# Expert rows gated and scattered onto x1, and a mixer front that loads x1 alone

## The edit

Every row that the experts gather now holds 256 channels, 48 weights and the 256 values of its sequence's gate, 560 floats; four DMAs of ScalarE's queue write the gate part in attention, where the zeroing of `acc` was. An expert's output is multiplied by weight and gate in one VectorE operation and scattered onto x1 itself. The weight buffers go from four to three. The mixer loads x1 alone; the shift of the norm is made on VectorE, and GpSimd's half product stands behind the rstd of the group that is two further on.

The diff, cut to its core: the removed lines of the mixer's front are in the listing above; of its queues the new parts follow whole.

```diff
-ROW = D + EX
+GATE = D + EX
+ROW = GATE + D
...
 # attention, ScalarE
-            nc.scalar.wait_ge(c.zeroed, 1)
             nc.scalar.wait_ge(x_loaded[1], 16)
-            nc.scalar.dma_start(acc.rearrange("(p n) d -> p n d", p=P), view(c.zero[:, :], [0, NT], [1, D])).then_inc(acc_cleared, 16)
+            for b in range(B):
+                gate = mod_dram[b, GB, :]
+                nc.scalar.dma_start(hrow[b * N:(b + 1) * N, GATE:ROW], bass.AP(gate.tensor, gate.offset, [[0, N], [1, D]])).then_inc(c.gates_spread, 16)
...
 # select, SyncE
-            nc.sync.dma_start(hrow.rearrange("(n p) d -> p n d", p=P)[:, :, D:ROW], w_tok[:, :, :]).then_inc(weights_stored, 16)
+            nc.sync.dma_start(hrow.rearrange("(n p) d -> p n d", p=P)[:, :, D:GATE], w_tok[:, :, :]).then_inc(weights_stored, 16)
...
 # experts
-NW, NX = 4, 6
+NW, NX = 3, 6
...
-            nc.gpsimd.wait_ge(c.acc_cleared, 16)
+            nc.gpsimd.wait_ge(c.gates_spread, 16 * B)
...
-                            out=acc, out_offset=bass.IndirectOffsetOnAxis(idx[:, g % 2, e % EG, t:t + 1], 0),
+                            out=x1_dram, out_offset=bass.IndirectOffsetOnAxis(idx[:, g % 2, e % EG, t:t + 1], 0),
...
-                        m = nc.vector.tensor_scalar(ye[:, t, :], ye[:, t, :], xg[:, e % NX, t, D + e:D + e + 1], None, ALU.mult)
+                        m = nc.vector.scalar_tensor_tensor(out=ye[:, t, :], in0=ye[:, t, :], scalar=xg[:, e % NX, t, D + e:D + e + 1],
+                                                           in1=xg[:, e % NX, t, GATE:ROW], op0=ALU.mult, op1=ALU.mult)
...
 # the mixer's front, the new SyncE, GpSimd, VectorE and ScalarE parts
             def sp():
+                for g in range(2):
+                    nc.sync.dma_start(x_all[:, g * G:g * G + G, :], x1_t[:, g * G:g * G + G, :]).then_inc(x_loaded[g % 2], 16)
                 nc.sync.dma_start(ca_row[:, :, :], everyone(mod_dram[1][:, CA, :])).then_inc(rows_loaded, 16)
                 nc.sync.dma_start(sa_row[:, :, :], everyone(mod_dram[1][:, SA, :])).then_inc(rows_loaded, 16)
+                for g in range(2, NG):
+                    nc.sync.wait_ge(x_loaded[g % 2], 16 * (g // 2))
+                    nc.sync.dma_start(x_all[:, g * G:g * G + G, :], x1_t[:, g * G:g * G + G, :]).then_inc(x_loaded[g % 2], 16)
 
             def pool():
                 p = c.pool
                 for g in range(NG + 2):
                     if g < NG:
+                        s = g % 2
+                        nc.gpsimd.wait_ge(mean_var, g + 1)
                         nc.gpsimd.tensor_scalar(rs[:, s, 0, :], mv[:, s, :, 1], LN_EPS, None, ALU.add).then_inc(p.sem, 1)
                         p.n += 1
                         nc.gpsimd.wait_ge(p.sem, p.n)
+                        if g >= 2:
+                            nc.gpsimd.wait_ge(normal, g - 1)
+                        nc.gpsimd.tensor_tensor(rs[:, s, 1, :], rs[:, s, 0, :], c.minus_half[:, :], ALU.pow).then_inc(rstd, 1)
+                    if g >= 2:
+                        e = g - 2
+                        here = xn[:, e % NB, half:G, :]
+                        if e == 0:
+                            nc.gpsimd.wait_ge(rows_loaded, 32)
+                        nc.gpsimd.wait_ge(normal, e + 1)
+                        nc.gpsimd.tensor_tensor(here, here, view(ca_row[:, e * G // TB, :], [0, half], [1, D]), ALU.mult).then_inc(scaled, 1)
 
             def dve():
                 d = c.dve
+                for g in range(NG + 2):
+                    if g < NG:
+                        nc.vector.wait_ge(x_loaded[g % 2], 16 * (g // 2 + 1))
+                        if g:
+                            nc.vector.wait_ge(mean_var, g)
                         for t in range(G):
+                            m = nc.vector.bn_stats(stats[:, t, :], x_all[:, g * G + t, :])
                         m.then_inc(d.sem, 1)
                         d.n += 1
                         nc.vector.wait_ge(d.sem, d.n)
+                        for t in range(G):
+                            m = nc.vector.bn_aggr(mv[:, g % 2, t, :], stats[:, t, :])
+                        m.then_inc(mean_var, 1)
+                    if 1 <= g <= NG:
+                        e = g - 1
+                        nc.vector.wait_ge(rstd, e + 1)
                         if e >= 2:
+                            nc.vector.wait_ge(normal, e - 1)
+                        nc.vector.scalar_tensor_tensor(out=shift[:, e % 2, :], in0=mv[:, e % 2, :, 0], scalar=-1.0, in1=rs[:, e % 2, 1, :],
+                                                       op0=ALU.mult, op1=ALU.mult).then_inc(shift_made, 1)
                     if g >= 2:
                         e = g - 2
+                        b, here = e * G // TB, xn[:, e % NB]
+                        if e == 0:
+                            nc.vector.wait_ge(rows_loaded, 32)
                         nc.vector.wait_ge(normal, e + 1)
+                        nc.vector.tensor_tensor(here[:, 0:half], here[:, 0:half], view(ca_row[:, b, :], [0, half], [1, D]), ALU.mult).then_inc(d.sem, 1)
                         d.n += 1
                         nc.vector.wait_ge(d.sem, d.n)
                         nc.vector.wait_ge(scaled, e + 1)
+                        nc.vector.tensor_tensor(view(h3[:, :, :], [1, G], [NT, D], at=e * G), here, view(sa_row[:, b, :], [0, G], [1, D]), ALU.add).then_inc(h3_made, 1)
 
             def act():
                 for g in range(NG):
+                    s, to = g % 2, xn[:, g % NB]
+                    if g >= NB:
+                        nc.scalar.wait_ge(h3_made, g - NB + 1)
                     nc.scalar.wait_ge(shift_made, g + 1)
                     for t in range(G):
+                        m = nc.scalar.activation(to[:, t, :], x_all[:, g * G + t, :], ACT.Identity, bias=shift[:, s, t:t + 1], scale=rs[:, s, 1, t:t + 1])
                     m.then_inc(normal, 1)
...
```

More of the change, by code:

```diff
@@ L426, in attention_fills, with attention @@
     return fill
-def attention(c, a, x, x1_dram, hrow, logits_dram, mod_dram, acc):
+def attention(c, a, x, x1_dram, hrow, logits_dram, mod_dram):
     nc = c.nc
@@ L568, in attention @@
         x1_stored, h2_stored, logits_stored = c.stage_sems("x1_stored", 2), c.stage_sem("h2_stored"), c.stage_sem("logits_stored")
-        acc_cleared = c.acc_cleared
         mean_var, rstd, x_normal = (c.stage_sem(n) for n in ("x_mean_var", "x_rstd", "x_normal"))
@@ L1457, with experts @@
 PW = RADIX * EG
-NW, NX = 4, 6
-def experts(c, a, hrow, acc, idx_dram, hi, lo):
+NW, NX = 3, 6
+def experts(c, a, hrow, x1_dram, idx_dram, hi, lo):
     nc = c.nc
@@ L1690, in experts, with mixer @@
         c.meet()
-def mixer(c, x_all, x1_dram, acc, kernel_dram, conv, mod_dram):
+def mixer(c, x_all, x1_dram, kernel_dram, conv, mod_dram):
     nc = c.nc
     x1_t = x1_dram.rearrange("(n p) d -> p n d", p=P)
-    acc_t = acc.rearrange("(n p) d -> p n d", p=P)
-    NA, half = 4, G // 2
+    NB, half = 4, G // 2
     with ExitStack() as st:
@@ L1702, in mixer @@
         with ExitStack() as tmp:
-            gb_row, ca_row, sa_row = (c.sbuf(f"mix_{n}", [P, B, D], stack=tmp) for n in ("gb", "ca", "sa"))
-            sums = c.sbuf("expert_sums", [P, NA, G, D], stack=tmp)
+            ca_row, sa_row = (c.sbuf(f"mix_{n}", [P, B, D], stack=tmp) for n in ("ca", "sa"))
+            xn = c.sbuf("mix_norm", [P, NB, G, D], stack=tmp)
             stats, mv = c.sbuf("mix_stats", [P, G, 6], stack=tmp), c.sbuf("mix_mean_var", [P, 2, G, 2], stack=tmp)
             rs = c.sbuf("mix_rstd", [P, 2, 2, G], stack=tmp)
-            rows_loaded, x_loaded, sums_loaded = c.stage_sem("mix_rows_loaded"), c.stage_sems("mix_x_loaded", NA), c.stage_sems("sums_loaded", NA)
@@ L1708, in mixer @@
-            gated, added, mean_var, shift_made, normal, scaled = (
-                c.stage_sem(n) for n in ("sums_gated", "sums_added", "mix_mean_var", "mix_shift_made", "mix_normal", "mix_half_scaled"))
-            rstd = c.stage_sem("mix_rstd_made")
+            shift = c.sbuf("mix_shift", [P, 2, G], stack=tmp)
+            rows_loaded, x_loaded = c.stage_sem("mix_rows_loaded"), c.stage_sems("mix_x_loaded", 2)
+            mean_var, rstd, shift_made, normal, scaled = (
+                c.stage_sem(n) for n in ("mix_mean_var", "mix_rstd_made", "mix_shift_made", "mix_normal", "mix_half_scaled"))
@@ L1712, in sp @@
             def sp():
-                nc.sync.dma_start(gb_row[:, :, :], everyone(mod_dram[0][:, GB, :])).then_inc(rows_loaded, 16)
+                for g in range(2):
+                    nc.sync.dma_start(x_all[:, g * G:g * G + G, :], x1_t[:, g * G:g * G + G, :]).then_inc(x_loaded[g % 2], 16)
                 nc.sync.dma_start(ca_row[:, :, :], everyone(mod_dram[1][:, CA, :])).then_inc(rows_loaded, 16)
                 nc.sync.dma_start(sa_row[:, :, :], everyone(mod_dram[1][:, SA, :])).then_inc(rows_loaded, 16)
[L1716 to L1720, removed]
+                for g in range(2, NG):
+                    nc.sync.wait_ge(x_loaded[g % 2], 16 * (g // 2))
```

(35 more changed lines are left out.)

## What the kernel has to compute

```python
# layer 0
x = x + ga * attention(layernorm(x) * (1 + ca) + sa)
h = layernorm(x) * (1 + cb) + sb
vals, idx = top_k(logits.T, cap)               # 48 experts, 256 tokens each
w = softmax(vals)
y = expert_mlp(h[idx]) * w[..., None]
x = x + gb * zeros.at[idx].add(y)              # gb: one row of 256 for each sequence
# layer 1
sa, ca, ga, sb, cb, gb = mod1
h = layernorm(x) * (1 + ca) + sa
x = x + ga * ssm_convolution(h)
h = layernorm(x) * (1 + cb) + sb
x = x + gb * channel_mix(h)
```

## The kernel as it stood

| what | us |
|---|---|
| time, median of three runs (2466.29 to 2474.96) | 2470.32 |
| the profiled execution's own time | 2466.76 |
| its span | 2465.0 |
| TensorE busy in the span | 1899.9 |
| VectorE, ScalarE, GpSimd busy | 1318.2, 770.2, 829.4 |
| stretch 1600 to 1790 (experts): TensorE busy, of 190 | 190.00 |
| stretch 1930 to 2100 (end of the experts, mixer's front): TensorE busy, of 170 | 19.06 |
| the same stretch: GpSimd busy, VectorE busy | 123.14, 91.39 |
| from one expert's hidden product to the next | 10.87 |
| from one round of the mixer's front to the next | 7.42 |
| in a round: rstd's addition (GpSimd), four aggregations, VectorE's half product | 0.23, 0.38, 0.72 |
| in a round: GpSimd's half product (128x512) | 1.71 |

### One profiled run, no edit

How to read it: one execution, slowest core, us unless ns; L and a number is a source line. 1 busy time by engine, 2 the same in 40 slices (tenths; PEclk the granted TensorE clock), 3 DMA queues, 4 the chain that set the end, 5 groups by cost and what they waited for, 6 DMA issues and landing times.

```text
span 2465.0 us, 29755 instructions
## 1 busy us (share of the span) xinstructions
PE 1899.9 (77%) x11244; PEld 1466.7 (60%) x11244; DVE 1318.2 (53%) x2447; ACT 770.2 (31%) x1335; POOL 829.4 (34%) x812
## 2 busy tenths in 40 slices
PE   3889998899899979942512699999999600896887
PEld 1556675776577647631211599999999500774665
DVE  3464776477647764727787424324321167445663
ACT  0231343134313422414531233333333122113443
POOL 0110332133313330445200345545444299002343
PEclk7789999999999989965555799999999755997999
DMA  3500011001100100131005266767667343540111
GB/s 101 172 30 14 27 45 46 28 27 45 47 28 26 39 27 28 54 65 37 0 2 123 56 167 165 184 166 176 169 167 191 86 155 102 153 136 18 35 43 51
DMA packets 261144, 199.08 MB, mean 81 GB/s; under 512 B 83948, under 2 KB 256420, under 8 KB 260780
## 3 DMA queue, kind: packets, MB, share of 16 engines
q1 hardware_dynamic: 227260, 161.16, 22.7%
q0 software_dynamic: 18432, 27.54, 5.3%
q10 hardware_dynamic: 15312, 8.49, 1.2%
HBM read 147.50 MB, written 49.64 MB: 80 GB/s over the span
## 4 chain that ended last, share of the span: by engine, by line
PE 70%; DVE 15%; POOL 6%; DMA 4%; issue 2%; SPq 1%; ACT 1%; POOLq 0%; DVEq 0%; ACTq 0%; another core or an unknown queue 0%
PE ps L1588 13%; PE ps L1600 7%; PE ps L674 5%; PE ps L651 5%; PE ps L697 5%; PE ps L622 4%; PE ps L714 4%; DVE junk_dve L1353 3%; PE ps L2016 3%; PE ps L2024 2%; PE ps L2037 2%; PE ps L729 2%; PE ps L640 2%; PE ps L630 2%; PE ps L705 2%
## 5 line engine op out<-in xcount | busy, mean ns | idle before, releaser
L1588 PE MATMUL ps<-gatheredT,w 128*128 128x256 f32 x1536 | 340.6, 380 | 0.0
L1588 PEld LDWEIGHTS ps<-gatheredT,w 128*128 128x128 f32 x1536 | 289.0, 191 | 37.5
L1552 POOL DMA_INDIRECT acc<-expert_out,token_index x96 | 167.3, 1743 | 273.8 <-DVE expert_out L1682 259.1
L1678 DVE TENSOR_TENSOR expert_out<-ps,b_rows 128x512 f32<-128x512 f32 x48 | 33.2, 692 | 371.2 <-PE ps L1600 371.2
L1018 POOL TENSOR_TENSOR numerators<-numerators,eps_kv_sum 128x272 f32<-128x272 f32 x64 | 48.6, 759 | 526.6 <-DVE numerators L851 526.4
L1631 ACT ACTIVATE hiddenT<-ps,b_columns 128x256 f32<-128x256 f32 x384 | 159.8, 472 | 168.9 <-PE ps L1588 168.8
L1600 PEld LDWEIGHTS ps<-w,hiddenT 128*128 128x128 f32 x1536 | 181.6, 194 | 3.4 <-issue 1.0
L1600 PE MATMUL ps<-w,hiddenT 128*128 128x64 f32 x1536 | 179.4, 276 | 0.9 <-DVE expert_out L1678 0.9
L1839 PE MATMUL ps<-h_by_channel,into 128*16 128x64 f32 x512 | 26.2, 226 | 152.0 <-DVE ps L1872 152.0
L779 DVE TENSOR_REDUCE key_max<-ps 128x8 f32<-128x512 f32 x128 | 86.1, 687 | 99.5 <-PE ps L651 99.5
L651 PE MATMUL ps<-features,kT 128*128 128x512 f32 x256 | 135.5, 656 | 2.4 <-DVE key_features L790 2.4
(11 more groups left out here) (318 smaller groups left out, 3903.4 us busy)
## 6 DMA issues: line engine op xcount, KB each, us to landing
w<-in_L_ffn_W_dram SPq DMA_DIRECT2D x48, 1024.0 KB, 6.0
toeplitz_reversed<-kernel_dram SPq DMA_DIRECT2D x32, 512.0 KB, 4.0
w<-in_L_ffn_W_dram SPq DMA_DIRECT2D x48, 256.0 KB, 6.5
x_tiles<-in_L_attn_query_dram SPq DMA_DIRECT2D x16, 512.0 KB, 4.0
acc<-zero ACTq DMA_DIRECT2D x1, 8192.0 KB, 27.7
x_again<-in_L_attn_query_dram SPq DMA_DIRECT2D x16, 512.0 KB, 4.0
x_dram<-x_again SPq DMA_DIRECT2D x16, 512.0 KB, 3.1
hrow<-expert_in SPq DMA_DIRECT2D x16, 512.0 KB, 2.9
```

Source lines behind the costliest of these rows:

```text
L1552: nc.gpsimd.indirect_dma_start(out=acc, out_offset=bass.IndirectOffsetOnAxis(idx[:, g % 2, e % EG, t:t + 1], 0), in_=y[:, e % 3, t, :], in ...
L1588: m = nc.tensor.matmul(f.ps[:, j % 2 * CAP:(j % 2 + 1) * CAP], w1[:, e % NW, j // 2 * KH + k, j % 2 * P:j % 2 * P + P], xgT[:, e % 2, k, : ...
```

## Expected

TensorE was taken to bound the experts, a GpSimd-VectorE loop the mixer's front: from 1973, thirteen rounds of 7.1 us reach 2065, plus 12 gives 2077, 23 us earlier; less 1 or 2 at the experts' start. Forecast 2448 us, range 2437 to 2465.

## Timing with the edit

| what | before | after |
|---|---|---|
| time, median of four runs, us | 2468.31 (2464.18 to 2474.96) | 2511.98 (2502.89 to 2512.76) |
| the profiled execution's span, us | 2465.0 | 2511.0 |

The account below looks back on a forecast made before the run.

Parts of the forecast that it names:

- the gate fill replaces the clearing of 8 MB early in attention: Early in attention: writing the gates takes the place of clearing 8 MB; little gained elsewhere, no time given to the exchange.
- the strongest way to slower: Experts: wider gathers slow weight loads past their smaller lead; some 45 experts wait 1 us each, 2493 us; slower 0.08.
- The mixer's front: Mixer before TensorE's last wait for h3: thirteen rounds and a tail end at 2077, 23 us earlier than 2100.5.
- a round of 7.1 us: Mixer's front, one group's loop through GpSimd and VectorE: summed to 7.1 us, against 7.42 before.
- the statistics of the third group: Start of the mixer's front: x1, loaded first, lands near 1967; the third statistics stand near 1973.
- The bet that GpSimd's operations would fall back to the times they have elsewhere: Mixer's loop: GpSimd mostly runs while VectorE waits, so power and half product were taken at 1.6 and 1.1 us.
- the power that makes rstd: GpSimd in the mixer's loop: taken at 1.6 us; 2.41 beside VectorE's h3 write, 1.04 elsewhere.
- GpSimd's half product: GpSimd in the mixer's loop, for group g-2: taken at 1.1 us; 1.04 elsewhere against 1.7 here before.
- Rstd's addition: Small operation before the power in the mixer's loop: taken at 0.23 us of the round.
- The handovers between the engines in a round: Mixer's loop, passing work between engines: taken at 0.4 us per round.
- The 8.9 us that the prediction gave a round: Mixer's loop with both GpSimd times unrelieved: 8.9 us a round, and the gain nearly gone.
- The experts: Bound by TensorE; weight loads land in 6.0 us, about 10.3 ahead of use; longer gathers cost 1 or 2 us.

## Looking back

### Why the prediction was wrong

**The main cause.** The four DMAs that write the gate rows hold ScalarE's own queue. They were put ahead of all of attention's work on ScalarE, their issues took 67.5 us in sum (0.58, 6.88, 31.50 and 28.49), and TensorE's first projection, which needs ScalarE's hT (the normalised input, turned), moved from 73.3 to 137.2 us. Of these 63.9 us of delay the mixer's front gave 26.5 back, and 8.6 more went elsewhere, so that the span became 46 us longer. With the four DMAs made into one (the same rows, which then came at some 200 GB/s), the kernel took 2440.9 us where the kernel before took 2465.7 (ratio 0.990, 0.987 to 0.994), and where the change as made took 2512.0. With one DMA that reads a single row 8192 times, at 55 to 80 GB/s where it ran alone and 132.7 us to landing, it took 2442.5: the transfer's slowness behind the engine's back costs nothing that can be measured, the hold of the issuing engine makes the loss.

**The step that failed.** The prediction said that "the gate fill replaces the clearing of 8 MB early in attention" and gave this exchange no term in its sum; the bytes were the only size it named. The bytes, equal in both, were not what counted. The clearing was one DMA, issued in 0.61 us; the fill is four, and the third and fourth issue ended only about when the first and the second DMA had landed. And each of the four reads one row of 1 KB 2048 times; these rows came mostly at 60 to 70 GB/s, the clearing's at 340 to 390. Both matter: four issues that read 2048 different rows each were held 16.9 us and the kernel took 2454.3 us; four that read SBUF were held 16.5 us. So about 12 us of the 64 come with four issues whatever they read, and the other 52 with the repeated row. A range of 2437 to 2465 had no room for this: the strongest way to slower was sought in the weight loads of the experts, which did not move.

**The mixer's front: right.** It was forecast to end 23 us earlier, by a round of 7.1 us in place of 7.42 and an earlier start. From the stage's first DMA to TensorE's first product it took 26.5 us less, with a round of 6.73; the statistics of the third group began 10.2 us into the stage, where some 10.6 were forecast. The bet that GpSimd's operations would fall back to the times they have elsewhere, once VectorE waits for them, held: the power that makes rstd took 1.04 us (1.6 assumed, 2.41 before), GpSimd's half product (the scaling of half of a group's normalised rows) 1.26 (1.1 assumed, 1.71 before). Two smaller terms were mis-sized. Rstd's addition took 0.65 against 0.23: it now runs beside VectorE's half product, and the first two additions, which have none beside them, took 0.24 and 0.23. The handovers between the engines in a round came to some 0.1 us, not 0.4. The 8.9 us that the prediction gave a round in which both GpSimd operations stay slow are 8.55 by its own terms. The Trainium skill, SBUF — State Buffer, section "SBUF: two separate sides", says that VectorE and GpSimd share one port pair, which a GpSimd operation or, beside one that reads SBUF, a VectorE operation of two SBUF inputs holds to its end while the other engine waits. These numbers agree: 2.41 us beside VectorE's h3 write of two SBUF inputs, 1.04 with VectorE idle.

**The experts: right.** One or two us were allowed for wider gathers; selection and experts together took 0.9 us more. The weight loads landed in 6.0 us as before, so three buffers were enough. Weight times gate took 0.48 us where the weight alone took 0.35, off the path.

**The sum.** Without the hold the forecast of 2448 would have stood: the two forms that have none took 2440.9 and 2442.5, which is 24.7 and 22.3 us less than the kernel before measured beside them; some 22 were forecast.

**Not settled.** Attention after its first projection took 1024.9 us, 6.7 more than before. In the four other forms of the gate fill it took 1016.7 to 1019.6, and 1019.6 in the one whose rows were as slow, so slow rows alone do not account for it. The granted clock was 0.89 against 0.93 in the second hundred us of it, but no run isolates this. And the runs show later issues of a queue held while its earlier DMAs are under way, though one DMA of 8192 rows returns at once; they don't show what is counted.

### What to carry to other kernels

A DMA is costed twice: its landing, and the time that its issue holds the engine whose queue it stands in. Several large DMAs in a row on an engine that has work of its own can hold that engine for a large part of their transfer, so make them one, or (not tried here) issue them where the engine has nothing to do. A fill from DRAM that repeats one row is to be priced as its own kind of transfer, not by the bytes of a fill from SBUF.

### What the runs showed of the hardware

- One 1 KB row of DRAM read 8192 times by one DMA ran at 55 to 80 GB/s (132.7 us for 8 MB). Four rows read in turn ran at some 200 (45.7 us), 8192 different rows at 320 to 380.
- One DMA of 8192 rows was issued in 0.58 to 0.64 us, however slow its rows. Four DMAs of 2048 rows took 16.5 to 16.9 us to issue with fast rows and 67.5 with slow ones; the third and fourth issue ended between 0.6 us before and 4.4 us after the landing of the first and the second DMA. The Trainium skill, DMA: Bandwidth & Descriptors, section "Issuing engines are not separate DMA queues", calls the sequencer's time to initiate a DMA "usually small relative to the DMA itself"; here it was 67.5 us for four, about half of the 132.7 us that such rows took for the whole 8 MB, and the measurement decides.
